# Two transformer layers on Trainium2: the last eight states of a selective scan in two passes over halves of the tokens

## The chip, the cores and the metric

The kernel runs on all eight cores of one Trainium2 chip. Each core computes one of eight batch elements with the same program; nothing passes between cores. The metric is the device time of the slowest core in microseconds, as the median of several runs. A core has five engines with queues of their own that run in order: TensorE (PE; its weight loads are shown as PEld), VectorE (DVE), ScalarE (ACT), GpSimd (POOL) and SyncE (SP), which issues most of the DMAs. They wait for one another by semaphores. PSUM, into which TensorE writes, has eight banks of 128 x 512 floats.

## What is computed

For 1024 tokens of 256 channels, two layers with a norm, a modulation and a gate around each part: layer 0 is attention and a small feed-forward, layer 1 is a selective scan (512 channels, 16 states) and a feed-forward of 1024 hidden units, whose butterfly factors are folded into its weights. The change concerns layer 1:

```python
xr, z = split(x @ W_in.T);  xs = silu(conv(xr) + conv_b)
dt = softplus(dt_r @ W_dt.T + b_dt);  dt_r, b_sel, c_sel = split(xs @ W_x.T)
def step(h, inp):                                  # over the tokens
    h = exp(dt_t * a_diag) * h + (dt_t * x_t) * b_t
    y = einsum('bds,bs->bd', h, c_t) + D * x_t
x = x + ga * ((y * silu(z)) @ W_out.T)
h = layernorm(x) * (1 + cb) + sb
x = x + gb * (butterfly(gelu(butterfly(h @ W_exp))) @ W_con + biases)
```

## The kernel before

Tokens are tiled by 128 (`NT` = 8 tiles, two halves of `TH` = 4), inner channels by 128 (`DTL` = 4 tiles). The norms, projections and the convolution that lead to the scan run half by half, under the attention. Their order on each engine is written out: every part is a generator that yields a due time and then issues its instructions, and `advance` (L449) always takes the part with the least due time. The times only make an order; in the run each engine works down its queue. Two parts of the first and two of the second half of the gates `z` (`gate_of_x`, L1662) lie among them: the first half's four products are due at 90, 94, 98 and 102; the second half's four come behind all of this, ahead of the first turns of the scan. ScalarE copies each out of PSUM (`keep_z`, L877) and turns all eight by Silu behind the scan (L936).

The scan has channels on partitions and tokens along the row. It goes state by state (16), and in each state over four channel tiles, each of 1024 tokens, in a ring:
- GpSimd makes the drive, delta times x times the state's row of B (L728), four slots ahead; SP loads the rows of B, spread over all partitions (L582), two in turn.
- ScalarE makes the decay, an exponential, into two pairs of PSUM banks (L923).
- VectorE scans (L1314), the decay from PSUM and the drive from SBUF, into eight state slots.
- TensorE turns the four tiles of a state, so that tokens are on partitions: eight tiles of 128 tokens, four turns each (L1751), into banks 0 and 1.
- The turned states, times C, are added up. Of the eight token tiles VectorE adds the even ones into `y_s` (`add_y`, L1302). ScalarE scales the odd ones by C (L910); TensorE sums tiles 1 and 5 in banks 2 and 3 (L1729), GpSimd adds 3 and 7 into `y_s` (L717).

On VectorE the two additions of a state lie between the scans of the next. Behind the last state comes the tail, for all eight token tiles: the gate product on VectorE (L1339), its turn on TensorE (L1766), ScalarE's copy (L942), the projection (L1776), the residual addition (L1076) and the norm's statistics. Then `norm_half` for each half (VectorE from L1202, ScalarE L815, TensorE's turns L1558, ScalarE L823), the up product (L1791, eight tiles of 128 hidden units a half, over four banks), GELU (L956), GpSimd's addition of the biases (L738), the down product (L1801, per token tile), the last residual addition and the store. A product of floats is two records in the trace.

## Time and profile before

| | us |
|---|---|
| median of 3 runs (lowest, highest) | 641.27 (639.88, 642.2) |
| the profiled execution | 635.61 |
| its span, first to last instruction of the slowest core | 633.8 |
| spans of the eight cores | 629.4 to 633.8 |

The span of the profiled execution is 1.8 us shorter than its time; that execution was 5.66 us shorter than the median. All rows below are of its slowest core, with times from the span's start. The mean granted clock of TensorE was 0.911 of 2.4 GHz on that core. From the first scan at 360.55 us to the last at 538.50 us is 28% of the span, and from the end of the last scan to the end 93 us.

### The profile page before, as it was taken

What the parts mean: (1) busy time and instruction counts of PE and PEld (TensorE: products, weight loads), DVE (VectorE), ACT (ScalarE), POOL (GpSimd) and SP (SyncE); (2) the same over time, 40 slices, a digit from 0 to 9 for tenths busy, and PEclk for the clock granted to TensorE, in tenths of its full rate; (3) what the DMA queues carried; (4) which work ended last, traced back from release to release, by engine and by line L of the source; (5) the groups of instructions that cost most, each with busy time, mean ns of one, the idle gap of its engine ahead of it and who ended that gap; (6) DMA issues with size and microseconds to landing.
All of it is one profiled execution on the core that took longest, in us unless ns stands there. A gap on an engine that the chain in (4) does not pass through costs nothing.

```text
span 633.8 us, 9291 instructions; the slowest of 8 cores (629.4 to 633.8 us)
## 1 busy us (share of the span) xinstructions
PE 511.9 (81%) x3700; PEld 331.6 (52%) x3700; DVE 432.4 (68%) x708; ACT 285.7 (45%) x362; POOL 296.3 (47%) x210
## 2 busy tenths in 40 slices
PE   2999288999989999998998958566666666789997
PEld 2845165555545777664443335434444444475486
DVE  3247468698989414558755899999999999462011
ACT  0313011344333768654654455665556655545400
POOL 1000013399999301001000699999999999202000
PEclk9889678699989999998998667998888888998999
DMA  8955477000000000000001101100111110000001
GB/s 219 305 130 170 156 206 220 3 3 4 1 3 2 4 3 2 2 1 2 2 0 36 66 34 34 67 33 37 63 35 51 49 34 1 1 1 1 0 18 50
DMA packets 19681, 32.44 MB, mean 51 GB/s; under 512 B 4051, under 2 KB 12755, under 8 KB 19635
## 3 DMA queue, kind: packets, MB, share of 16 engines
q1 hardware_dynamic: 18406, 30.73, 15.8%
q10 hardware_dynamic: 1232, 1.12, 0.5%
q8 instruction: 29, 0.48, 0.3%
q14 instruction: 14, 0.11, 0.1%
HBM read 24.25 MB, written 1.21 MB: 40 GB/s over the span
## 4 chain that ended last, share of the span: by engine, by line
PE 47%; DVE 20%; POOL 13%; issue 11%; DMA 4%; ACT 4%; SPq 1%; DVEq 0%; ACTq 0%; POOLq 0%
POOL arena L728 10%; DVE slots L1153 6%; PE PS L1548 5%; PE PS L1801 4%; PE PS L1505 4%; PE PS L1791 4%; PE PS L1518 4%; PE PS L1416 3%; DVE arena L1314 3%; POOL arena L717 3%; PE PS L1375 3%; PE PS L1776 2%; DVE arena L1302 2%; DMA arena<-arena 2%; DMA arena<-in_WqT 2%
## 5 line engine op out<-in xcount | busy, mean ns | idle before, releaser
L728 POOL TENSOR_TENSOR arena<-arena 128x1024 f32<-128x1024 f32 x64 | 149.6, 2363 | 54.7 <-DMA arena<-b_d 48.7
L1751 PE MATMUL PS<-ident,arena 128*128 128x128 f32 x448 | 80.2, 312 | 66.0 <-DVE arena L1302 57.4
L1314 DVE TENSOR_TENSOR_SCAN arena<-PS,arena 128x1024 f32<-128x1024 f32 x56 | 126.9, 2272 | 2.8 <-ACT PS L923 2.8
L1751 PEld LDWEIGHTS PS<-ident,arena 128*128 128x128 f32 x448 | 59.2, 160 | 103.8 <-DVE arena L1302 43.6
L1153 DVE TENSOR_REDUCE slots<-PS 128x1 f32<-128x512 f32 (+3 forms) x152 | 93.2, 658 | 26.5 <-PE PS L1508 24.6
L896 ACT ACTIVATE arena<-PS 128x1024 f32<-128x1024 f32 x72 | 73.5, 1024 | 68.4 <-PE PS L1518 53.1
L923 ACT ACTIVATE PS<-arena,a_neg 128x1024 f32<-128x1024 f32 x64 | 71.3, 1115 | 8.4 <-DVE arena L1314 7.0
L1505 PE MATMUL PS<-arena 96*128 96x512 bf16 (+3 forms) x192 | 60.1, 351 | 5.5 <-DVE n_pieces L1168 2.7
L1518 PE MATMUL PS<-arena 99*128 99x128 bf16 x576 | 56.8, 222 | 0.4 <-ACT arena L896 0.4
L1548 PE MATMUL PS<-arena 128*32 128x128 f32 x1152 | 51.7, 283 | 0.0
L1302 DVE SCALAR_TENSOR_TENSOR arena<-PS,c_t,arena 128x512 f32<-128x512 f32 x64 | 46.1, 721 | 4.8 <-PE PS L1751 4.8
L1518 PEld LDWEIGHTS PS<-arena 99*128 99x128 bf16 x576 | 41.8, 99 | 13.4 <-issue 6.9
L1076 DVE TENSOR_TENSOR X<-X,PS 128x256 f32<-128x256 f32 x16 | 6.7, 420 | 57.3 <-PE PS L1801 48.3
L700 POOL TENSOR_TENSOR X<-X,bias_out 128x1024 f32<-128x1024 f32 x2 | 4.7, 2358 | 83.3 <-ACT hT L823 83.3
L910 ACT ACTIVATE diag_w<-PS,c_t 128x512 f32<-128x512 f32 x32 | 21.9, 686 | 37.8 <-PE PS L1751 37.8
L910 ACT ACTIVATE z_first<-PS,c_t 128x512 f32<-128x512 f32 x32 | 21.9, 686 | 31.1 <-PE PS L1751 31.1
L1548 PEld LDWEIGHTS PS<-arena 128*32 128x32 f32 x1152 | 25.7, 109 | 16.4 <-issue 12.0
L670 POOL TENSOR_TENSOR w_c<-w_c,sin 128x512 f32<-128x512 f32 x1 | 1.3, 1262 | 68.6 <-DVE sin L1020 68.6
L1505 PEld LDWEIGHTS PS<-arena 96*128 96x128 bf16 x192 | 19.6, 103 | 25.3 <-DVE slots L1153 15.1
L1791 PE MATMUL PS<-hT,w_exp 128*128 128x512 f32 x64 | 27.8, 592 | 0.0
L1801 PE MATMUL PS<-w_con,arena 128*128 128x256 f32 x128 | 27.8, 379 | 0.0
L1508 PE MATMUL PS<-mask_qk,identb 128*128 128x128 bf16 x128 | 27.6, 239 | 0.0
(236 smaller groups left out, 930.0 us busy)
## 6 DMA issues: line engine op xcount, KB each, us to landing
arena<-b_d SPq DMA_DIRECT2D x16, 512.0 KB, 3.8
arena<-arena SPq DMA_DIRECT2D x22, 256.0 KB
z_first<-in_x SPq DMA_DIRECT2D x2, 512.0 KB, 8.4
arena<-in_WqT SPq DMA_DIRECT2D x1, 1024.0 KB, 11.7
arena<-in_WkT SPq DMA_DIRECT2D x1, 1024.0 KB, 14.9
w_in<-in_WvT SPq DMA_DIRECT2D x1, 1024.0 KB, 16.2
X<-in_L_ffn_W_expT SPq DMA_DIRECT2D x1, 1024.0 KB, 8.7
w_con<-in_L_ffn_W_con SPq DMA_DIRECT2D x1, 1024.0 KB, 8.7
```

The costliest lines, as they stand in the source:

```text
L728: u_ready.step(pool.tensor_tensor(u_r[n % URING], dtx[:, d], bb[(s + 1) % 2], ALU.mult))
L896: ins = A(pT[g % P_RING], PS[:, 2 * (g % 2):2 * (g % 2) + 2, :].rearrange("p a n -> p (a n)"), ACT.Exp, scale=SCALE)
L923: a_ready.step(A(a_psum[n % 2], dt_t[:, d], ACT.Exp, scale=a_neg[:, s:s + 1]))
L1153: smax_read.step(V.tensor_reduce(slots[:, h * NT + q:(h + heads - 1) * NT + q + 1:NT, a // HALF:a // HALF + 1], parts, AX_X, ALU.max))
L1302: y_added.step(V.scalar_tensor_tensor(out=y_s[:, i], in0=whole(TURN_BANKS[i % 2]), scalar=c_t[:, i, s:s + 1], in1=y_s[:, i], op0=ALU.mult, ...
L1314: h_ready.step(V.tensor_tensor_scan(h_r[n % HRING], a_psum[n % 2], u_r[n % URING], 0.0, ALU.mult, ALU.add))
L1505: last = mm(PS[:, bank, at:end], q_st[0:KROWS, h + i, q * P:(q + 1) * P], k_st[0:KROWS, h + i, a:z], start=True, stop=not diag)
L1518: last = mm(o, k_st[0:NEAR, h, k * P:(k + 1) * P], q_st[0:NEAR, h, q * P:(q + 1) * P], start=True, stop=k < q)
L1548: last = mm(PS[r:r + 32, 4, (q % 4) * P:(q % 4 + 1) * P], v_flat[:, v:v + 32], pT[(n // PER_CHUNK) % P_RING][:, (n % PER_CHUNK) * P:(n % P ...
L1751: last = tr(PS[:, TURN_BANKS[n % len(TURN_BANKS)], d * P:(d + 1) * P], h_r[(s * DTL + d) % HRING][:, i * P:(i + 1) * P], ident[:, :])
L1791: last = mm(PS[:, n % 4, :], w_exp[:, k, f * P:(f + 1) * P], hT[:, k, g * HALF:(g + 1) * HALF], start=(k == 0), stop=(k == CT - 1))
L1801: last = mm(PS[:, 4 + i % 4, 0:C], gl[:, f, i * P:(i + 1) * P], w_con[:, f, :], start=(f == 0), stop=(f == FT - 1))
```

## The change

The first eight states stay as they are. The last eight run twice: all eight over the first 512 tokens, then all eight over the last 512, each tile starting from the last column that the first pass left (ScalarE copies these 32 columns, `h_last`). So the scan has 24 passes and 96 tiles, 32 full and 64 half. A half decay takes one bank of a ring of three (4, 5, 6), so that bank 7, and bank 2 once its sum is read, are free for the first half's tail. That tail (gate product, projection, norm, feed-forward, addition) gets due times under the second pass, on all engines; the second half's tail follows the scan as before, with the same four banks for its products. Scan, turns, additions and tail are now all parts with due times, by a full tile of 3.0 and a half tile of 1.6.

The gates change too. The first half's products are due at 80 to 92 instead of 90 to 102, the second half's at 112 to 118 among the convolution and the x projection of the second half; ScalarE applies Silu at once as it reads them, so the eight Silus behind the scan and the copies go. SP stores the output instead of ScalarE. Several buffers move (the normed rows into `w_in1`, the GELU's rows of the first half into `dt_t` and `dtx`, gate products into `z_first`, `w_v` and `w_c`).

The diff, cut to the scan and the tail:

```diff
+    SPLIT = 8
+    PASSES = [(s, None) for s in range(S - SPLIT)] + [(s, h) for h in range(NH) for s in range(S - SPLIT, S)]
+    SPLIT_AT, TILES = (S - SPLIT) * DTL, len(PASSES) * DTL
+    FULL_US, HALF_US = 3.0, 1.6
+    def at_tile(n):
+        return FULL_US * min(n, SPLIT_AT) + HALF_US * max(n - SPLIT_AT, 0)
+    def turn_time(r, i):
+        return at_tile((r + 1) * DTL) + 0.05 + SPAN[r] * (i - tiles_of(r)[0]) / len(tiles_of(r))
+    def a_banks(n):
+        if n < SPLIT_AT:
+            return ((4, 5), (6, 7))[n % 2]
+        return ((4, 5, 6)[(n - SPLIT_AT) % 3],)
+    Z_BANKS, Z_PLACE = ((2, 3), (6, 7)), ((80, 4), (112, 2))
+    LN_BANKS = {1: FRONT, 2: FRONT, 3: ((7, 2), (6, 7))}
+    GT_BANKS, OUT_BANKS, F_BANKS, DOWN2_BANKS = ((7,), (6, 7)), ((2,), (4, 5)), ((7, 2), (0, 1, 2, 3)), ((7, 2), (4, 5, 6, 7))
+        def after_scan(h, us):
+            return at_tile((len(PASSES) - SPLIT * (1 - h)) * DTL) + us
...
@@ on GpSimd
+            def drives():
+                for n in range(TILES):
+                    yield at_tile(max(n - URING, 0))
...
+                    u_ready.step(pool.tensor_tensor(drive(n), dtx[:, d, pass_cols(r)], rows, ALU.mult))
+            def last_part(h):
+                yield after_scan(h, 20)
+                wait(ln_hT[3][h], CT)
...
-                z_kept.step(A(z_tiles[i], whole(Z_BANKS[i // TH][i % 2]), ACT.Copy))
+                    z_ready.step(A(z_tiles[n], whole(Z_BANKS[h][i % 2]), ACT.Silu))
...
@@ on ScalarE
+            def decays():
+                for n in range(TILES):
+                    yield at_tile(n - 1 if n < SPLIT_AT else n - 2) + 0.02
...
+            def last_states():
+                for m in range(SPLIT * DTL):
+                    n = SPLIT_AT + m
+                    yield at_tile(n + 1) + 0.1
+                    wait(h_ready, n + 1)
+                    h_kept.step(A(h_last[:, m:m + 1], state(n)[:, HALF - 1:HALF], ACT.Copy))
+            def last_part(h):
+                for i in range(TH):
+                    yield after_scan(h, 6.2 + 1.3 * i)
...
+                yield after_scan(h, 17)
+                norm_odd(3, h)
+                yield after_scan(h, 19)
+                norm_turned(3, h)
+                for f in range(FT):
+                    yield after_scan(h, 24.5 + 4.2 * (f // 2))
+                    if h == 0 and f == 0:
+                        wait(u_ready, S * DTL)
+                    wait(f_psum[h], f + 1)
+                    f_ready[h].step(A(gl[h][f], whole(F_BANKS[h][f % len(F_BANKS[h])]), ACT.Gelu, bias=gelu_b[:, f:f + 1]))
...
@@ on VectorE
+            def scans():
+                for n in range(TILES):
+                    yield at_tile(n)
...
+                    first, kept = 0.0, n - HRING - SPLIT_AT
+                    if PASSES[r][1] == 1:
+                        m = n - SPLIT_AT - SPLIT * DTL
+                        first, kept = h_last[:, m:m + 1], max(kept, m)
+                    if kept >= 0:
+                        wait(h_kept, min(kept + 1, SPLIT * DTL))
+                    h_ready.step(V.tensor_tensor_scan(state(n), decay(n), drive(n), first, ALU.mult, ALU.add))
+            def added_states():
+                for m, (r, i) in enumerate(EVEN):
+                    yield at_tile(tile_of(r, i) + DTL) + 0.1
...
+            def last_part(h):
+                for i in range(TH):
+                    yield after_scan(h, 5 + 1.3 * i)
...
+                    yg_ready.step(V.tensor_tensor(yg[n % 2], y, z_tiles[n], ALU.mult))
+                for i in range(TH):
+                    yield after_scan(h, 8.8 + 1.3 * i)
+                    add_residuals(h, 0, i, OUT_BANKS[h][i % len(OUT_BANKS[h])])
+                yield after_scan(h, 14)
+                norm_half(3, h)
+                for i in range(TH):
+                    yield after_scan(h, 43 + 4 * i)
+                    wait(x_biased1, h + 1)
+                    add_residuals(h, 1, i, DOWN2_BANKS[h][i % len(DOWN2_BANKS[h])])
...
@@ on TensorE
+            def last_part(h):
+                turns, outs, ups, downs = GT_BANKS[h], OUT_BANKS[h], F_BANKS[h], DOWN2_BANKS[h]
+                for i in range(TH + 2):
+                    yield after_scan(h, 5.6 + 1.3 * i)
...
+                yield after_scan(h, 17.5)
+                norm_half(3, h)
+                for f in range(FT):
+                    yield after_scan(h, 20.5 + 2.1 * f)
...
+                    if f >= len(ups):
+                        wait(f_ready[h], f + 1 - len(ups))
...
+                for i in range(TH):
+                    yield after_scan(h, 39 + 4 * i)
...
+                    for f in range(FT):
+                        if f == FT // 2:
+                            yield after_scan(h, 41 + 4 * i)
+                        last = mm(PS[:, downs[i % len(downs)], 0:C], gl[h][f][:, i * P:(i + 1) * P], w_con[:, f, :],
+                                  start=(f == 0), stop=(f == FT - 1))
...
+            advance(due([turned_states(), summed_states()] + [last_part(h) for h in range(NH)]), DONE - 1)
```

## Rows read from the trace of the kernel before

**Rows 1.** Windows: us, busy us (instructions) by engine, PEclk, DMA, GB/s.

```profile
450.00:541.00 91.00, 56.49 (x288) 37.63 (x288) 91.00 (x65) 54.78 (x65) 88.91 (x47) 0.91 0.10 35
...
574.00:603.00 29.00, 29.00 (x76) 13.53 (x75) 4.31 (x23) 12.46 (x20) 3.45 (x2) 0.99 0.00 0
```

**Rows 2.** Groups by line, 380 to 634 us; last two: whole span.

```profile
L728 POOL TENSOR_TENSOR arena<-arena 128x1024 f32<-128x1024 f32 x54 | 126.4, 2366 | 0.9 <-DVE arena L1314 0.9
L1314 DVE TENSOR_TENSOR_SCAN arena<-PS,arena 128x1024 f32<-128x1024 f32 x49 | 111.3, 2272 | 0.2 <-ACT PS L923 0.2
L910 ACT ACTIVATE z_first<-PS,c_t 128x512 f32<-128x512 f32 x31 | 21.3, 686 | 30.0 <-PE PS L1751 30.0
L1339 DVE TENSOR_TENSOR arena<-arena,low_w 128x512 f32<-128x512 f32 x2 | 1.4, 693 | 4.2 <-ACT low_w L936 4.2
L1076 DVE TENSOR_TENSOR X<-X,PS 128x256 f32<-128x256 f32 x16 | 6.7, 420 | 57.3 <-PE PS L1801 48.3 <-PE PS L1776 9.0
L876 ACT ACTIVATE a_neg<-a_neg 128x16 f32<-128x16 f32 x1 | 0.2, 215 | 0.0
arena<-b_d SPq DMA_DIRECT2D x16, 512.0 KB, 3.8
```

**Rows 3.** Timeline of the scan, VectorE and GpSimd: start us, us, instruction.

```profile
449.40 4.69 POOL L728 TENSOR_TENSOR arena<-arena 128x1024 f32<-128x1024 f32 x2
449.83 0.72 DVE L1302 SCALAR_TENSOR_TENSOR arena<-PS,c_t,arena 128x512 f32<-128x512 f32 x1
450.47 2.27 DVE L1314 TENSOR_TENSOR_SCAN arena<-PS,arena 128x1024 f32<-128x1024 f32 x1
454.03 1.29 POOL L717 TENSOR_TENSOR arena<-arena,z_first 128x512 f32<-128x512 f32 x1
...
538.50 2.27 DVE L1314 TENSOR_TENSOR_SCAN cos<-PS,arena 128x1024 f32<-128x1024 f32 x1
```

**Rows 4.** Chain of waits that ended last, behind the scan: start us, us, what.

```profile
542.18 0.86 PE PS L1729 x2
...
550.85 0.70 DVE arena L1339
...
554.93 0.44 PE PS L1766 x4
555.37 1.73 PE PS L1776 x8
...
566.56 0.29 DVE mv L1202 x4
...
574.60 5.15 PE PS L1791 x12
...
602.94 27.64 PE PS L1801 x128
```

**Rows 5.** Ahead of the scan: TensorE's timeline, then windows of the stretch.

```profile
340.43 1.10 PE L1642 MATMUL PS<-arena,w_x 128*96 128x512 f32 x2 [1.19 <-ACT arena L859]
...
354.73 5.98 PE L1671 MATMUL PS<-w_in,hT 128*128 128x512 f32 x8
...
324.00:341.00 17.00, 14.65 (x51) 6.82 (x50) 11.28 (x16) 8.50 (x12) 0.00 (x0) 1.00 0.01 1
...
344.00:358.00 14.00, 14.00 (x31) 6.36 (x31) 10.99 (x9) 2.75 (x4) 7.49 (x4) 0.50 0.24 75
```

**Rows 6.** Timeline of a delta product beside the drives of GpSimd.

```profile
348.44 2.34 POOL L728 TENSOR_TENSOR arena<-arena 128x1024 f32<-128x1024 f32 x1 [48.65 <-DMA arena<-b_d]
348.56 2.77 DVE L1266 TENSOR_TENSOR arena<-arena 128x512 f32<-128x512 f32 x1 [2.03 <-ACT arena L867]
...
351.47 2.34 POOL L728 TENSOR_TENSOR arena<-arena 128x1024 f32<-128x1024 f32 x1 [0.69 <-DVE arena L1266]
```

**Rows 7.** ScalarE timeline behind the scan: a copy, then a table load.

```profile
571.24 1.45 ACT L823 ACTIVATE hT<-PS,mod_b 128x512 f32<-128x512 f32 x2 [0.55 <-PE PS L1558]
...
572.70 1.28 ACT L956 ACT_TABLE_LOAD   x1
```

452 lines of the change are left out of this document (204 added, 248 removed).

## The prediction, made before the change was timed

> **What bounds the kernel now.** The windows come first. From 450 to 541 us, the second half of the scan, VectorE is busy all the time and GpSimd for 88.9 of 91 us, TensorE for 56.5 at a mean granted clock of 0.91; from 574 to 603 TensorE works without a break and VectorE for 4.3 of 29 us [rows 1]. So two stages with opposite limits follow one another, and the change lays part of the second beside part of the first.
>
> The groups by line give the prices [rows 2]. In the timeline 31 tiles take 88.03 us, 450.47 to 538.50, so 2.84 each: the weighted addition counts 0.64 (449.83 to 450.47), the scan the other 2.20; each record overlaps the next by 0.07 [rows 3]. A state has four tiles, so 11.36 us on VectorE; GpSimd needs four drives and two additions, 4 x 2.31 + 2 x 1.23 = 11.7 (two drives from 449.40 to 454.03 [rows 3]; an addition is 1.29), and starts four tiles ahead. The chain of waits after the scan is almost all TensorE: projection 1.73 us and four turns 0.44 for a tile of 128 tokens, up product 0.43 a record (64 records), down product 27.64 for 128 records [rows 4].
>
> **The price of a half tile.** No row has a scan over 512 tokens. A VectorE operation of 512 elements takes 693 ns, one of 256 takes 420 [rows 2]: 1.07 ns an element and 0.15 fixed. A scan of 1024 takes 2272, so 2.07 ns an element, and 512 take 1.21, less 0.07 of overlap: 1.14. Bounds are 1.10 (half of 2.20) and 1.27; I take 1.15. GpSimd's half drive has the shape of its addition: 1.29 [rows 3], 1.23 without the overlap. ScalarE's half decay is priced as its 512-wide scaling, 0.69, 0.61 apart [rows 2].
>
> A half pass (four half scans, two additions) then costs VectorE 4 x 1.15 + 2 x 0.64 = 5.9 us, GpSimd 5 x 1.23 = 6.15, ScalarE 6 x 0.61 = 3.7, TensorE 16 turns (1.76), one sum of 0.86 [rows 4] and a gap of 0.25: 2.9. Two half passes make 11.8 for the 11.36 of a full state. GpSimd is slower by 0.25 a pass, 2 us in eight, and lives on its lead, so VectorE sets the pace. Of the 32 added copies of a last column four fall to a first-half pass; at 0.22 each, a tiny ScalarE operation [rows 2], they fit into its 2.2 us of slack. SP issues 24 loads of B rows instead of 16 and waits for the drives of the pass before last; a load landed in 3.8 us [rows 2] and GpSimd needs 6.15 for a pass, so it is hidden. The output stores go from ScalarE's queue to SP's behind these loads, which are long issued by then: no cost.
>
> **What moves ahead of the scan.** The four gate products of the second half leave the scan's start, where they were hidden (the first 8 records in 5.98 us, while VectorE and GpSimd made delta products and drives [rows 5, 6]), and go between the convolution's products; their 6.9 us at full clock (16 records of 0.43) are priced there. By the order of due times two stand ahead of the last convolution product and two between the second and third product of the x projection. Some 2 to 3 of the 6.9 fill time in which TensorE is idle (2.35 of the 17 us from 324 to 341), so the last x projection, at 340.43, comes about 4 us later, and behind it the copy, the B rows' way through memory and the first drive, at 348.44, move with it [rows 5, 6]. Against this, three of the eight delta-times-x products waited for a drive: started 0.12 us after it, one took 2.77 us instead of 0.69 [rows 2, 6]. TensorE ran at clock 0.50 from 344 to 358 after its waits, and at 1.00 before [rows 5]. Filled waits may keep it at 1.00, and then most of these products are over before the later first drive and the loop drive, product, drive (3.03 us a round, 348.44 to 351.47 [rows 6]) falls away. So the scan starts between 1.5 us earlier and 5 later; I take 1.5 later. The first half's gate products only change places among other TensorE work, and Silu instead of a copy costs the same beside a table that is loaded there anyway. The eight Silus behind the scan, before the first gate at 550.85, go.
>
> **First pass.** Full scan number 32 starts at 450.47 [rows 3]. With 1.5 us of shift, eight half passes and two additions left from the last full state, 8 x 5.9 + 1.3 = 48.3, the second pass begins at 500.3.
>
> **Second pass.** It carries half of the tail. Its own need is 47 us on VectorE, 49 on GpSimd, 30 on ScalarE, 23 on TensorE. The tail's half adds to VectorE 4 gate products (2.6), 4 residual additions and their statistics (3.3), the norm chain (3.6), 0.8 of final additions: 10.3; to TensorE 8.7 of projection with turns, 0.9 of norm turns, 13.75 up, some 12 down: 35; to ScalarE 16 us, of which 8 table loads, since GELU pairs stand between exponentials; 2.35 to GpSimd. No engine is over 62 us, but each runs a fixed order, and the load comes in turns. I walk the orders by the due times:
> - The first half pass with two gates: 5.9 + 1.3 + 0.7 of waiting for a drive: 7.9.
> - Projection. One bank takes the turned gate and one the product, so product, addition and next product alternate, and VectorE's additions stand in its queue between scans: it waits for TensorE four times (1.4, 1.7, 0, 1.6), and the scans wait behind. 11.5 of its own work and 4.7: 16.2.
> - Norm and first two up products: VectorE has a pass and the chain, 5.9 + 3.6 + 1.2, then TensorE 0.5 of turns, 3.4 of products, 1.8 of turns and sum and the last GELU's 1.1: 17.5; plus 2.2, because TensorE has little to do for 9 us and comes back at clock 0.50, as in [rows 5]: 19.7.
> - Six more up products. Two banks, so each pair waits for the GELUs of the pair before. ScalarE per pair: two loads of 1.28 [rows 7], two GELUs 1.2, 2.6 decays, 1.3 scalings, 0.2 lost overlap: 6.3; the first of three pairs 7.2: 19.6 altogether, where VectorE alone would need 11.6. The row shows a load that begins where the copy before it ends (571.24 + 1.45) and no gap. The Trainium skill ("ScalarE: Activation LUTs", "What ACT_TABLE_LOAD costs") counts about 1.38 us of draining beside each load of 1.28. No row here shows that; by it three pairs would take 8.3 us longer and the sum below would be 646. I go by the row. ScalarE also waits, ahead of the first GELU, for the 64 drives up to the end of the first pass, which are done.
> - From the seventh GELU to the last scan: one GELU 0.6, five half down products 8.7, and 5.6 of turns, sums and their waits: 14.9.
>
> Sum 78.3. Bounds: 62 if the queues never wait for each other, 92 if the 35 us of TensorE and the norm chain stood bare beside VectorE's own. The norm chain beside drives has no row here: between 0 and five drives of 1.23, 6.2 us; I took 1.2, because a slowed scan leaves GpSimd idle with its ring full.
>
> **Behind the last scan.** Left-over down products and the last turns up to the first gate: 7.1 (before: from 540.77 to 550.85, 10.1 us [rows 3, 4], with Silu's table and the first Silus in them). Then 2.1 to the projection, 4 x 1.73 + 2 x 0.44 + 0.4, 1.4 for addition and statistics, 6.1 from norm to turned rows (566.56 to 572.69 [rows 4, 7]), 2.2 for the clock, 13.75 up, 1.1 for the last GELU, 13.8 down, 3.2 to the end: 51.9. Before it was 83 from the same point.
>
> 500.3 + 78.3 + 7.1 + 51.9 = 637.6 against a span of 633.8. The profiled execution took 635.61; the median of runs, 641.27, is 1.009 times that. (637.6 + 1.8) x 1.009 = **645 us**. Anything within 0.3%, 1.9 us, is no change that can be measured.
>
> **Rivals.** *The cover holds.* If the half passes give way more loosely than my walk, because TensorE takes its pieces in the gaps of 3 us that every half pass leaves, the second pass takes 63 and the left-overs 4: 619 span, **627 us**. For it: no engine is over 62 us, and TensorE was idle for 34.5 of 91 us [rows 1]. Against it: the alternation through single banks. It decides where the second pass is below 73 us; there the change is faster. This is the case on the other side. Chance 0.35.
>
> *Dear table switches.* If a change of table between two functions stops ScalarE for as long again as the load itself, which the one switch from Softplus to the exponential, off any full queue, could hide, a pair takes 6.3 + 2.6 us, three pairs 7.7 more; the decays queue behind it and VectorE behind them. With a scan start at its late end, 3.5 more: 648.8 span, **656 us**. The rows of [rows 7] speak against it. The Trainium skill ("ScalarE: Activation LUTs", "What ACT_TABLE_LOAD costs") states such a draining; of what it states the trace shows only the 1.28. Chance 0.12.
>
> *The scan start alone.* Clock 0.50 at the delta products: 3.5 later, **649 us**. Chance 0.08. *The order doesn't overlap* is excluded: the due times put six of eight half down products ahead of the last scan in TensorE's one queue.
>
> My forecast has 0.45, with a range of its own of 637 to 653. From these: faster 0.33 + 0.075, same 0.02 + 0.095 + 0.01, slower the rest. The range 622 to 658 reaches from the loose case to the dear one.
>
> **What would show it.** Eight loads of 1.28 between exponentials; scans some 1.45 us apart in the first pass and about 2.4 in the second; VectorE waiting for turns and residual products; the first scan within 362 +- 3; last scan to end near 59 us. Wrong if the second pass is near 60, if the first half's products run on behind it, or if half scans take over 1.3.

## The result, and the profile after

| | before | after |
|---|---|---|
| median of 4 runs (lowest, highest), us | 640.58 (639.77, 642.2) | 662.87 (660.03, 663.38) |
| the profiled execution | 635.61 | 663.38 |
| spans of the eight cores | 629.4 to 633.8 | 649.4 to 661.6 |

The change made the kernel slower: ratio 1.0347, 95% interval 1.0313 to 1.0380. The slowest core sets the time (span, granted clock). That it lies 12 us behind the fastest is not new: in the executions of the kernel before that were timed beside the experiments, the spans of the eight cores spread by 5 to 16 us.

```profile
core 1: 661.6 us, clock 0.892
```

The rows of after are of core 1 where no other is named. Windows first (columns as in [rows 1]): a stretch ahead of the scan, the first pass, the second pass, the tail.

```profile
326.00:342.00 16.00, 16.00 (x40) 8.55 (x39) 4.94 (x8) 4.29 (x6) 0.00 (x0) 0.50 0.00 0
...
465.00:517.00 52.00, 35.59 (x163) 22.65 (x162) 47.61 (x50) 36.73 (x82) 48.45 (x41) 0.84 0.13 41
518.00:600.00 82.00, 63.50 (x271) 41.84 (x270) 59.51 (x82) 48.32 (x70) 48.71 (x38) 0.90 0.08 23
601.00:661.00 60.00, 48.65 (x191) 33.62 (x189) 12.82 (x40) 13.78 (x20) 5.22 (x3) 0.91 0.04 14
```

In the second pass, 518 to 600, no engine is full: TensorE has 63.5 of 82 us, VectorE 59.5. In [rows 1] VectorE was busy all of 91 us. The groups by line of both passes, 465 to 600, give the new prices that [rows 2] could not show:

```profile
L790 POOL TENSOR_TENSOR arena<-arena 128x512 f32<-128x512 f32 x61 | 76.8, 1279 | 30.5 <-DVE arena L1376 18.8 <-DVE cos L1376 11.8
...
L1376 DVE TENSOR_TENSOR_SCAN arena<-PS,h_last,arena 128x512 f32<-128x512 f32 x28 | 35.2, 1271 | 4.5 <-ACT PS L984 2.6 <-PE PS L1800 1.8
L1376 DVE TENSOR_TENSOR_SCAN arena<-PS,arena 128x512 f32<-128x512 f32 x28 | 33.0, 1206 | 1.8 <-PE PS L1800 1.8
...
L1386 DVE SCALAR_TENSOR_TENSOR arena<-PS,c_t,arena 128x512 f32<-128x512 f32 x34 | 24.9, 733 | 15.7 <-PE PS L1800 15.6
```

A half scan takes 1.21 us, 1.27 with a pointer to the last column; a drive 1.26 (76.8/61); the prices were right. Last, the chain of waits behind the scan, against [rows 4]: the same TensorE chain, now for one half: projection, up product, down product.

```profile
611.38 1.73 PE PS L1837 x8
...
626.80 16.68 PE PS L1849 x32
...
644.33 14.07 PE PS L1862 x64
```

From the timelines of VectorE of all eight cores I take the starts of the stages (mean over the cores, us). "Full" is from the first scan to the first half scan, the tail from the end of the last scan to the end; e1 to e18 are the experiments below. In the profiled executions of e2, e3 and e4 cores 4 to 7 ran at a lower clock (0.85 to 0.90), as happens in some executions of the kernel before too, so their first scan is that of cores 0 to 3 alone, and the ratios below leave the executions that it made slow out.

| | first scan (range) | full | first pass | second pass | tail |
|---|---|---|---|---|---|
| before | 358.6 (356.6 to 360.6) | 179.6 (16 states) | | | 93.3 |
| after | 364.3 (360.7 to 372.5) | 92.6 (8) | 51.1 | 84.3 | 60.5 |
| e1 before + gates | 365.6 (360.7 to 370.4) | 179.7 | | | 90.1 |
| e2 gates back | 357.0 (353.1 to 359.8) | 92.8 | 51.2 | 85.2 | 60.1 |
| e3 tail behind | 365.7 (361.3 to 370.6) | 92.6 | 51.4 | 50.5 | 111.9 |
| e4 no table switch | 365.4 (360.7 to 371.0) | 92.3 | 51.4 | 80.6 | 61.0 |
| e5 first gates at 90 | 359.9 (357.1 to 362.5) | 92.6 | 50.8 | 85.2 | 60.1 |
| e6 filler | 366.8 (362.2 to 373.1) | 92.5 | 51.2 | 84.8 | 60.2 |
| e7 downs later | 359.5 (356.5 to 365.2) | 92.9 | 51.7 | 83.8 | 58.4 |
| e8 Silu early | 361.0 (356.6 to 365.0) | 179.5 | | | 91.7 |
| e9 stretched | 358.0 (349.9 to 364.0) | 92.4 | 51.2 | 79.6 | 60.4 |
| e10 e4 + e7 | 358.9 (355.3 to 362.3) | 92.6 | 52.1 | 79.9 | 57.2 |
| e11 two banks | 357.4 (353.1 to 363.2) | 92.7 | 64.1 | 83.4 | 59.7 |
| e12 four states | 358.4 (354.8 to 361.9) | 140.4 (12) | 24.7 | 40.5 | 71.9 |
| e14 four, sums later | 356.1 (352.2 to 361.8) | 134.7 (12) | 24.5 | 40.2 | 73.7 |
| e15 six, sums later | 357.3 (352.9 to 360.6) | 111.8 (10) | 36.1 | 51.2 | 73.5 |
| e16 e5, sums later | 362.3 (358.1 to 369.5) | 89.1 | 48.0 | 85.0 | 61.5 |
| e17 as e8 | 359.7 (356.0 to 363.7) | 179.7 | | | 91.2 |
| e18 as e15 | 357.6 (350.6 to 365.6) | 111.8 (10) | 36.2 | 51.2 | 72.9 |

**Where the time went**, as means: the tail gave 93.3 - 60.5 = 32.8 us. The second pass takes 84.3 with the first half's tail under it and 50.5 without (e3): 33.8. So the cover, the work of the scan that now lies beside that half of the tail, brought nothing. On top come the two bare passes, 51.1 + 50.5 against 89.8 for eight full states of before (179.6/2): 11.8; the eight full states, 2.8; the start of the scan, 5.7. Together 33.8 + 11.8 + 2.8 + 5.7 - 32.8 = 21.3, the difference of the mean spans (652.9 and 631.6).

### The profile page after: what moved, and what is told of

The parts are those of the page before. It is cut to its first block, busy times and chain, and to the rows that moved or that the text cites. A ratio compares the mean times of both kernels' runs of the same rounds, so it can differ in the third digit from the quotient of the medians.

```text
span 661.6 us, 9697 instructions; the slowest of 8 cores (649.4 to 661.6 us)
## 1 busy us (share of the span) xinstructions
PE 524.7 (79%) x3700; PEld 339.2 (51%) x3700; DVE 435.1 (66%) x740; ACT 301.3 (46%) x425; POOL 303.2 (46%) x242
## 3 DMA queue, kind: packets, MB, share of 16 engines
HBM read 24.25 MB, written 1.21 MB: 38 GB/s over the span
## 4 chain that ended last, share of the span: by engine, by line
PE 52%; DVE 23%; issue 9%; ACT 5%; DMA 4%; SPq 3%; POOL 2%; DVEq 0%; POOLq 0%; ACTq 0%
DVE arena L1376 6%; DVE slots L1218 5%; PE PS L1615 5%; PE PS L1849 4%; PE PS L1862 4%; PE PS L1572 4%; PE PS L1800 4%; PE PS L1585 4%; DVE arena L1386 3%; PE PS L1700 3%; PE PS L1812 3%; SPq L578 2%; PE PS L1837 2%; PE PS L1442 2%; POOL arena L790 2%
## 5 line engine op out<-in xcount | busy, mean ns | idle before, releaser
L790 POOL TENSOR_TENSOR arena<-arena 128x512 f32<-128x512 f32 (+1 forms) x96 | 156.1, 1646 | 94.8 <-DMA arena<-b_d 63.2
L1218 DVE TENSOR_REDUCE slots<-PS 128x1 f32<-128x512 f32 (+3 forms) x152 | 93.3, 657 | 28.2 <-PE PS L1575 25.2
L1800 PEld LDWEIGHTS PS<-ident,arena 128*128 128x128 f32 x448 | 61.5, 162 | 95.8 <-issue 43.8
L965 ACT ACTIVATE arena<-PS 128x1024 f32<-128x1024 f32 x72 | 73.5, 1024 | 67.0 <-PE PS L1585 50.8
L1376 DVE TENSOR_TENSOR_SCAN arena<-PS,arena 128x1024 f32<-128x1024 f32 (+1 forms) x56 | 96.3, 1741 | 5.9 <-PE PS L1800 3.3
L984 ACT ACTIVATE PS<-arena,a_neg 128x512 f32<-128x512 f32 (+1 forms) x96 | 79.2, 830 | 25.8 <-DVE arena L1376 24.3
L1376 DVE TENSOR_TENSOR_SCAN arena<-PS,h_last,arena 128x512 f32<-128x512 f32 x28 | 35.2, 1271 | 4.5 <-ACT PS L984 2.6
L1849 PE MATMUL PS<-hT,w_exp 128*128 128x512 f32 x64 | 33.7, 673 | 5.4 <-ACT hT L894 2.7
L997 ACT ACTIVATE diag_w<-PS,c_t 128x512 f32<-128x512 f32 x32 | 21.8, 680 | 25.4 <-PE PS L1800 25.3
L1572 PEld LDWEIGHTS PS<-arena 96*128 96x128 bf16 x192 | 19.7, 103 | 24.0 <-DVE slots L1218 14.9
L1862 PE MATMUL PS<-w_con,arena 128*128 128x256 f32 x128 | 29.2, 380 | 0.9 <-ACT arena L1025 0.9
```

The costliest lines, as they stand in the source:

```text
L790: u_ready.step(pool.tensor_tensor(drive(n), dtx[:, d, pass_cols(r)], rows, ALU.mult))
L965: ins = A(pT[g % P_RING], PS[:, 2 * (g % 2):2 * (g % 2) + 2, :].rearrange("p a n -> p (a n)"), ACT.Exp, scale=SCALE)
L984: a_ready.step(A(decay(n), dt_t[:, d, pass_cols(r)], ACT.Exp, scale=a_neg[:, PASSES[r][0]:PASSES[r][0] + 1]))
L1218: smax_read.step(V.tensor_reduce(slots[:, h * NT + q:(h + heads - 1) * NT + q + 1:NT, a // HALF:a // HALF + 1], parts, AX_X, ALU.max))
L1376: h_ready.step(V.tensor_tensor_scan(state(n), decay(n), drive(n), first, ALU.mult, ALU.add))
L1572: last = mm(PS[:, bank, at:end], q_st[0:KROWS, h + i, q * P:(q + 1) * P], k_st[0:KROWS, h + i, a:z], start=True, stop=not diag)
```

## Experiments

Each is given with its median and its ratio to the kernel before, timed beside it on the same chip, with the 95% interval; medians of different chips differ by up to 1.4% (before: 637.33 to 645.93). The diffs are cut to the lines that matter.

**The gates ahead of the scan: e1, e2, e5, e6.** e1 is the kernel before with only the change of the gates; e2 is the changed kernel with the gates of before (its first half through Silu at once, the second half's four Silus behind the last decay).

```diff
# e1, on the kernel before; e2 is the reverse on the changed one
-    Z_BANKS, Z_PLACE, Z_STEP = ((2, 3), (0, 1)), 90, 4
+    Z_BANKS, Z_PLACE = ((2, 3), (6, 7)), ((80, 4), (112, 2))
...
# e5, on the changed kernel
-    Z_BANKS, Z_PLACE = ((2, 3), (6, 7)), ((80, 4), (112, 2))
+    Z_BANKS, Z_PLACE = ((2, 3), (6, 7)), ((90, 4), (112, 2))
# e6, on the changed kernel: TensorE only
+            def filler():
+                for i in range(TH):
+                    yield 96 + 2 * i
+                    wait(z_ready, TH)
+                    for k in range(CT):
+                        mm(whole(Z_BANKS[0][i % 2]), hT[:, k, i * P:(i + 1) * P], w_in1[:, k, DI:2 * DI],
+                           start=(k == 0), stop=(k == CT - 1))
...
```

e1. 

> The kernel before with only the change of the gates (first half's products due at 80 to 92, second half's at 112 to 118, Silu at once, no Silus behind the scan). Theory 'gap': taking the products out of TensorE's waits under the second half's norm lets its granted clock fall to 0.50 near 320 to 345 us on some cores, the delta products come later there, first scan at 361 to 372 by core (before 357 to 361), and the time is 644 to 650 (3 us are saved behind the scan). Rival 'only queue order': no clock effect, first scan within 2 us of before on every core, 637 to 640. Rival 'chance': the late scan start of the changed kernel was one execution's accident, and some core of before shows it as often; then 638 to 641 as well, but with a spread of the first scan by core of under 5 us.

e2. 

> The changed kernel with the gates' products back where the kernel before has them (first half due at 90 to 102, second half at the scan's start, copied, its four Silus behind the last decay). Theory 'gap': first scan back at 357 to 361 on all cores, the spread of spans by core falls from 12 us to under 6, time 662 - 10 = 650 to 654. Rival: the late start comes from something else in the changed front (SP's or GpSimd's new order), first scan stays at 361 to 372 and the time at 660 to 664.

e5. 

> The changed kernel with one number put back: the first half's gate products due at 90 to 102 again instead of 80 to 92; the second half's stay at 112 to 118. Theory 'gap': it is the first half's products that covered TensorE's wait in the second half's norm; with them back the first scan starts at 357 to 362 on undisturbed cores (changed kernel 361 to 372) and the time falls by 5 to 9, to 654 to 658. Rival 'the second half's products': they stand in front of the x projection and cost their 6.9 us there whatever the first half's do; first scan stays at 361 to 370 and the time at 659 to 664.

e6. 

> The changed kernel with eight more products on TensorE, due at 96 to 102, whose results nobody reads (6.9 us of added work at full clock). Theory 'gap': more work makes it faster, because the clock no longer falls in the wait: first scan back to 357 to 363, 655 to 659. Rival 'queue order': the added 6.9 us delay the second half by 0 to 6.9 us more, first scan at 363 to 375, 662 to 668.

e1: 649.07 us, ratio 1.0061 (0.9999 to 1.0124); first scan 7 us later, tail 3.2 shorter; the interval just reaches 1. e2: 658.03, 1.0173 (1.0077 to 1.0270); first scan back. So the late start belongs to the gates. (The spread of the spans, which I expected to fall under 6 us, was 7.7 or more in every execution, as much as that of before beside it; it tells nothing of the gates.) e5: 654.49, 1.0238 (1.0198 to 1.0278): one number put back returns 4.4 of the 5.7 us; over the four executions of each, on different chips, the mean span falls from 654.4 to 648.2. e6: 662.01, 1.0352 (1.0298 to 1.0406): no gain. TensorE's timeline of after shows why:

```profile
305.67 0.70 PE L1674 MATMUL PS<-arena,diag_w 128*128 128x256 f32 x2 [1.22 <-ACT arena L916]
306.21 1.88 PE L1741 MATMUL PS<-w_in,hT 128*128 128x512 f32 x4
...
309.80 1.88 PE L1741 MATMUL PS<-w_in,hT 128*128 128x512 f32 x4
...
314.10 1.88 PE L1741 MATMUL PS<-w_in,hT 128*128 128x512 f32 x4
...
317.20 1.14 PE L1681 MATMUL PS<-ffn_rows,arena 64*128 64x256 f32 x8
...
325.05 2.07 PE L1719 MATMUL PS<-arena,w_dt 64*128 64x512 f32 x2 [1.55 <-DVE c_t L1322]
...
327.96 1.91 PE L1625 MATMUL PS<-ident,z_first 128*128 128x128 f32 x8
...
332.72 0.85 PE L1697 MATMUL PS<-hT,w_in 128*128 128x3 f32 x4
333.43 3.76 PE L1700 MATMUL PS<-hT,w_in 128*128 128x512 f32 x4
...
346.60 0.50 PE L1697 MATMUL PS<-hT,w_in 128*128 128x3 f32 x4
```

L1674 is the accumulation of layer 0's feed-forward for the second half, 20 records on which its norm, and so the x projection, wait. Three gate products (L1741) at earlier due times stand among them, and the accumulation's output product (L1681) comes 11.53 us after the first L1674. Then TensorE has little left to do (5.28 of the 8 us from 318 to 326): the granted clock falls, and the norm's turns (L1625) and the x products (L1697, L1700) run at half of full clock, 3.76 instead of 1.96. The same lines of e5 (core 1):

```profile
306.72 3.17 PE L1674 MATMUL PS<-arena,diag_w 128*128 128x256 f32 x12 [1.22 <-ACT arena L916]
...
310.58 1.89 PE L1674 MATMUL PS<-arena,diag_w 128*128 128x256 f32 x8
312.30 1.88 PE L1741 MATMUL PS<-w_in,hT 128*128 128x512 f32 x4
...
314.97 1.14 PE L1681 MATMUL PS<-ffn_rows,arena 64*128 64x256 f32 x8
...
324.38 1.88 PE L1741 MATMUL PS<-w_in,hT 128*128 128x512 f32 x4
326.09 1.04 PE L1625 MATMUL PS<-ident,z_first 128*128 128x128 f32 x8
...
329.32 1.96 PE L1700 MATMUL PS<-hT,w_in 128*128 128x512 f32 x4
...
336.64 0.50 PE L1697 MATMUL PS<-hT,w_in 128*128 128x3 f32 x4
```

Here one gate product stands among them, L1681 comes after 8.25 us, another gate product fills the wait ahead of the norm (TensorE is busy for 6.92 of the 8 us), and the x products run at 1.96. The first scans of core 1 lie 10 us apart (372.5 and 362.5): 3.3 are the place in the queue, and 8.1 the clock, from the norm's first turn to the third x product (18.64 us against 10.55); 1.4 go the other way.

The timelines of the other cores say how much of the mean is which. The 11.53 and 8.25 us are the same on all eight cores. With the gates of before (e2), all eight take 53.9 to 57.8 us from the first L1674 to the first scan, as before does (53.8 to 57.9); after takes 58.7 to 66.8. The clock costs 8.1 us on core 1, 4.6 on core 0 and only 0.5 to 0.7 on the other six, 2.0 as a mean. So in the mean of the cores the place in the queue (3.3) counts for more than the clock; on the slowest core it is the other way round. The second half's products bring the last x projection 4.1 us later behind the norm in e5 than in before, and the delta products then give 3.7 back, at a mean granted clock of 0.87 instead of 0.66. From the first L1674 to the first scan that leaves 0.4 us in e5, and 2.2 in e16, which has the same front; each is one execution.

e6 parts place and clock. In its window the clock is at 1.00, where after had 0.50:

```profile
326.00:342.00 16.00, 16.00 (x58) 7.82 (x57) 5.59 (x15) 5.47 (x9) 0.00 (x0) 1.00 0.00 0
```

Yet the added products (5.32 + 1.88 us) themselves stand ahead of the norm's turns, which come 14.6 us behind L1681 on all eight cores instead of 10.0 to 10.8, so its gain is spent. Both of e6's theories hold in part: a start as early as in e5 needs the products that fill the wait, and at the right place.

**What the cover costs: e3, e4, e7, e10, e11, e9.**

```diff
# e3, on the changed kernel: the first half's tail due behind the second pass
-            return at_tile((len(PASSES) - SPLIT * (1 - h)) * DTL) + us
+            return at_tile(TILES) + 100 * h + us
...
# e4 on the changed kernel, and e10 on e7: no GELU in the first half
-                    f_ready[h].step(A(gl[h][f], whole(F_BANKS[h][f % len(F_BANKS[h])]), ACT.Gelu, bias=gelu_b[:, f:f + 1]))
+                    f_ready[h].step(A(gl[h][f], whole(F_BANKS[h][f % len(F_BANKS[h])]),
+                                     (ACT.Exp, ACT.Gelu)[h], bias=gelu_b[:, f:f + 1]))
...
# e7, on e2: token tiles 2 and 3 of the first half's down product (banks 0, 1)
-                    yield after_scan(h, 39 + 4 * i)
+                    late = h == 0 and i >= 2
+                    yield after_scan(1, 17 + 0.1 * i) if late else after_scan(h, 39 + 4 * i)
...
# e11, on e7
-        return ((4, 5, 6)[(n - SPLIT_AT) % 3],)
+        return ((4, 5)[(n - SPLIT_AT) % 2],)
...
+    GT_BANKS, OUT_BANKS, F_BANKS, DOWN2_BANKS = ((7,), (6, 7)), ((2, 6), (4, 5)), ((7, 2, 6), (2, 3, 0, 1)), ((7, 2, 0, 1), (4, 5, 6, 7))
...
# e9, on e7: every due time of the first half's tail up to GELU times 1.25, its down products 8.5 later
+    STRETCH = (1.25, 1.0)
...
-                    yield after_scan(h, 20.5 + 2.1 * f)
+                    yield after_scan(h, STRETCH[h] * (20.5 + 2.1 * f))
...
```

e3. 

> The changed kernel with the first half's tail due behind the second pass: nothing but the scan runs in it. Theory 'the tail's queue entries hold the scans': the second pass falls from 83 us to what its own work needs, 48 to 51 (VectorE 47, GpSimd 49), and the total rises to 705 to 725, since two tails of 57 to 60 us stand one after the other. Rival 'the half tiles themselves': pointers to the last columns, half clock and shared banks keep the second pass above 60 even alone.

683.27 us in one run. The bare second pass takes 50.5: the half tiles are not what fills it. Its window (core 2) shows VectorE and GpSimd as the bounds:

```profile
504.00:554.00 50.00, 32.57 (x144) 20.99 (x144) 47.88 (x49) 30.34 (x47) 46.06 (x38) 0.83 0.11 32
```

The total rose less than I expected, by 20 and not by 42 to 62: alone the first half's tail takes 111.9 - 60.5 = 51.4. In the kernel before the second half adds only 32.8 to the first, because there one half's norm lies under the other's products. Its tail (core 2) shows it; TensorE is busy for 85 of 92 us:

```profile
539.00:631.00 92.00, 85.06 (x347) 58.91 (x344) 25.07 (x78) 30.56 (x47) 8.50 (x5) 0.98 0.03 10
```

The overlap of the halves thus hid 18.6 us before. The split hides 51.4 - 33.8 = 17.6 under the second pass and gives up that overlap.

e4. 

> The changed kernel with Exp in the place of GELU in the first half's feed-forward, so that ScalarE loads no table in the second pass (leaves the first half's GELU out). Theory 'ScalarE sets the pace of the up products': 8 loads of 1.28 go, three pairs shorten by 2 to 2.6 us each, second pass 83 to 75 to 77, time 654 to 657. Rival 'dear switches' (a drain beside each load): second pass 66 to 70, 646 to 650. Rival 'banks and TensorE': pairs stay at 6.4 to 7.6, time within 2 us of the changed kernel.

e7. 

> The changed kernel with the gates back as in e2 and half of the first half's down products (two of four token tiles, 6.9 us) moved from the end of the second pass into the second half's norm behind the scan, where TensorE waits some 5 us. Theory 'TensorE is the bound from the first up product on': second pass 83 to 76 to 78, last scan to end 61 to 60 to 63, time 650 to 653 where e2 gave 655.5 in its middle run. Rival 'the waits are in the projection and norm': second pass stays above 81 and the moved products cost the tail 2 to 7, 656 to 661.

e10. 

> e7 with Exp in the place of the first half's GELU as in e4 (leaves the first half's GELU out): both suspected limits of the up products eased at once. e4 alone took 3 us off the second pass (83 to 79.9), e7 alone nothing. Theory 'two limits of nearly the same size stand side by side (ScalarE with its loads, TensorE with up and down products)': together 6 to 9 us off, second pass 74 to 77. Rival 'neither bounds it, the projection and the order do': 79 to 80 again.

e4: 662.02, 1.0268 (1.0161 to 1.0375); second pass 3.7 shorter as a mean, on a chip where before took 645.93. These means need care, because the length of the second pass goes by core: on cores 0, 1 and 4 of after its first half pass takes 7.6 us at a granted clock of 1.00 and the whole 83.1; on the other five the first half pass takes 11.2 to 11.4 at 0.75 to 0.93, and the whole 83.9 to 85.9. Like with like, e4 gains 3.1 us (83.1 to 79.9, 85.9 to 82.7), all of it in the fifth and sixth half pass, where most of the GELUs lie. No expectation named 80 to 81; it lies nearest to the rival "banks and TensorE", and a drain at every load, which would have given 66 to 70, is out.

e7: 652.66, 1.0195 (1.0151 to 1.0239); second pass 83.8, on the single cores 82.8 to 85.8 where e2 has 82.9 to 85.9, tail 1.7 shorter: the rival on the second pass, though the moved products cost the tail nothing.

e10: 646.02, 1.0153 (1.0113 to 1.0193); 79.9, again the rival. One core of e10 shows what the clock is worth here: on core 7, where the second half pass, the projection, ran at 1.00, the second pass took 76.5; on the five cores that had 0.83 there, 79.8. In the stretch of the up products ScalarE is the full engine in after (core 2):

```profile
555.00:570.00 15.00, 11.98 (x45) 6.21 (x44) 9.41 (x10) 14.00 (x18) 11.02 (x9) 1.00 0.10 35
```

and with Exp in the place of GELU TensorE takes its place (e4, core 2):

```profile
560.00:575.00 15.00, 13.92 (x54) 7.37 (x53) 11.50 (x12) 10.10 (x18) 10.41 (x10) 1.00 0.13 35
```

e11. 

> e7 with half decays in a ring of two banks (4, 5) and bank 6 given to the first half's tail: projection alternates over banks 2 and 6, up products over 7, 2 and 6. Theory 'single banks': the waits of the residual additions for TensorE (4.1 us in e7) fall to 1 to 2 and GELU pairs loosen, second pass 83 to 78 to 80. Rival 'ring of three needed': decays come late behind each scan, VectorE waits for ScalarE by 0.1 to 0.3 a tile, second pass 84 to 90 and the first pass above 51.

665.16, 1.0428 (1.0382 to 1.0474): the second pass doesn't move (83.4), and the first rises to 64.1. The rival had the first pass rising, but by 13 us, more than it allowed, and in another way: on core 1 VectorE waits there 14.5 us for TensorE's turns (10.0 and 4.5 in the table of waits), not for decays. The decays wait 25.4 us for scans (18.8 and 6.6); in ScalarE's one queue they hold the scalings behind them, and TensorE's sum, with the turns behind it, waits for a scaling (waits of 449 to 513: us, times, longest):

```profile
PE PS L1836 <- ACT diag_w L1007: 13.8, 7, 3.1
```

e9. 

> e7 with the due times of the first half's tail, from the gate products to GELU, times 1.25 (GELU pairs 5.25 apart instead of 4.2); instructions and banks the same. Theory 'the fixed order pins the scan': in e7 14.5 us of the second pass come after the last GELU and hold nothing but scan and four pieces of down product, because the order lets the scan run only so far ahead; with the tail spread over more half passes the second pass falls from 83 to 74 to 78, time 644 to 648. Rival 'each wait simply moves along': the same waits stand between other scans, second pass 81 to 85, 651 to 655.

649.28, 1.0194 (1.0162 to 1.0226): 76.6 to 81.5, mean 79.6, between the two. The spread of due times gives 4 us of the second pass without any change of work, and 2.0 of them come back in the tail (60.4 against 58.4 in e7). The order is part of the cause; how much of it isn't shown, because the clock moved too: 76.6 to 76.9 on the three cores with 1.00 through the first two half passes, 81.1 to 81.5 on the five with less.

**The Silus: e8.** The kernel before, with the first half's gates through Silu at once and this:

```diff
-            for m in range(S * DTL - BEHIND, S * DTL):
-                scale_states(m)
             act.wait_ge(a_ready.sem, a_ready.at(S * DTL))
...
+            for i in range(TH, NT):
+                z_ready.step(A(z_tiles[i], z_tiles[i], ACT.Silu))
+            for m in range(S * DTL - BEHIND, S * DTL):
+                scale_states(m)
```

e8. 

> The kernel before with the first half's gates through Silu at once (in place of the copy) and the second half's four Silus right behind the last decay instead of behind the last scaling; nothing else. Theory: of the 10.1 us from the last scan to the first gate, 3 to 4 are the table and the first Silus, so last scan to end 93 to 90, time 2 to 4 us less than before (0.994 to 0.997). Rival: the four Silus with their table hold the scaling of the last states by as much, no difference (0.999 to 1.002).

640.44, 1.0009 (0.9983 to 1.0034). The tail fell by 1.6 as a mean; the time did not, within what this can tell.

**A smaller split: e12, e14, e15, and e16.** In e12 four states run twice; under the second pass lie only gate, projection and norm, and the first half's up and down products run behind the last scan beside the second half's chain. e15 has six states.

```diff
# e12, on e2 (e15: SPLIT = 6, ROOM = (3.2, 1.3))
+    SPLIT = 4
+    ROOM = (2.2, 1.3)
...
-                    yield after_scan(h, 20.5 + 2.1 * f)
+                    yield after_scan(1, 28 + 2.1 * f if h else 0.8 + 1.6 * f)
...
-                    yield after_scan(h, 39 + 4 * i)
+                    yield after_scan(1, 46 + 4 * i if h else 13.6 + 3.2 * i)
...
# e14, e15, and e16 on e5: TensorE's sums
-                    yield turn_time(r, i) + 1.6
+                    yield turn_time(r, i) + 3.4
```

e12. 

> A version built on what the runs showed: only the last four states run in two passes, gates as in e2, and of the first half's tail only gate, projection and norm lie under the second pass; its up products, GELUs and down products run behind the last scan, while the second half goes through gate, projection and norm (as the two halves overlap in the kernel before). No table switch between exponentials. Worked out for an undisturbed core with a first scan at 357: 12 full states 136.3, first pass 26.7, second 25.4 + 9.5 + 4 to 8 of waits = 39 to 43, tail 66 to 72 (TensorE's 55 for both feed-forwards, 9 for the projection, gaps): spans 625 to 636, time 634 to 645. Theory: it beats the changed kernel by 20 and is within 1% of before. Rival 'the second half's chain is not hidden under the first half's products': tail 76 to 84, time 645 to 655.

644.58, 1.0086 (1.0055 to 1.0118): the theory holds, tail 71.9, second pass 40.5; but twelve full states took 140.4, not 136.3.

e14. 

> e12 with one number changed: TensorE's sums of scaled states due 3.4 instead of 1.6 after their turn, so that they stand behind the last turn of a state and not in front of it. In e12 the twelve full states took 140.1 to 140.7 us from the first scan, where before's pace gives 135 (48 tiles of 2.81); every second state the first scan waited 1.0 us for the last turn of the state before last. Theory 'the sum in front of the last turn': the wait goes, 135 to 137, time 639 to 641, ratio to before 1.000 to 1.004. Rival: the turn is late for another reason (the bank's reader), 139 to 141 again, ratio 1.007 to 1.010.

e16. 

> e5 (the changed kernel with the first half's gate products due at 90) with only the sums 3.4 instead of 1.6 after their turn. Theory 'the sum in front of the last turn': the eight full states fall from 92 to 93 to 89.5 to 90.5, the passes change by under 1, time 651 to 653. Rival: full states stay at 92 to 93, 654 to 656.

e15. 

> e14 with six states in two passes and the first half's projection spread over more of the second pass (3.2 instead of 2.2 between token tiles). By the terms measured: 10 full states 113 to 115, first pass 6 x 6.2 = 37, second pass 37 + 9.5 of VectorE's own + 2 to 6 of waits = 49 to 53, tail 70 to 72: 270 to 276 behind the first scan, where before took 272.6. Theory: within 0.5% of before on either side. Rival 'each half state costs more than its cover brings': 278 to 284, ratio 1.01 to 1.02.

e16: 649.46, 1.0161 (1.0121 to 1.0201): full states 92.6 to 89.1, a little more than expected, and the first pass 50.8 to 48.0, which the expectation didn't foresee. The cause was the sum's place. TensorE's timeline of e5 (core 1): turns, the sum (L1812, 1.92), then the last turn of the state:

```profile
404.59 0.85 PE L1800 MATMUL PS<-ident,arena 128*128 128x128 f32 x4 [1.77 <-DVE arena L1386]
405.24 1.92 PE L1812 MATMUL PS<-z_first,ident 128*128 128x512 f32 x2
406.94 1.58 PE L1800 MATMUL PS<-ident,arena 128*128 128x128 f32 x7
```

VectorE's addition ends at 407.28 and the next scan waits for that last turn until 408.14:

```profile
406.56 0.72 DVE L1386 SCALAR_TENSOR_TENSOR arena<-PS,c_t,arena 128x512 f32<-128x512 f32 x1
408.14 2.29 DVE L1376 TENSOR_TENSOR_SCAN arena<-PS,arena 128x1024 f32<-128x1024 f32 x1 [0.86 <-PE PS L1800]
```

In e16 both turns stand ahead of the sum, and the scan waits for nothing (VectorE, then TensorE):

```profile
406.68 2.27 DVE L1376 TENSOR_TENSOR_SCAN arena<-PS,arena 128x1024 f32<-128x1024 f32 x1
```

```profile
404.06 1.94 PE L1800 MATMUL PS<-ident,arena 128*128 128x128 f32 x8 [1.78 <-DVE arena L1386]
405.80 1.54 PE L1812 MATMUL PS<-z_first,ident 128*128 128x512 f32 x2
```

e14: 637.21, 0.9957 (0.9939 to 0.9974), below the 1.000 to 1.004 that I expected; the full states fell from 140.4 to 134.7. e15: 637.20, 0.9953 (0.9931 to 0.9974). Both beat the kernel before, by 0.4 to 0.5%. The windows of e15's second pass and tail (core 2): VectorE full, then TensorE full, as in [rows 1], only with other shares:

```profile
509.00:559.00 50.00, 33.92 (x164) 25.56 (x164) 48.50 (x69) 28.52 (x46) 38.19 (x30) 0.83 0.07 22
560.00:632.00 72.00, 67.97 (x266) 46.80 (x266) 13.74 (x43) 18.61 (x29) 4.89 (x3) 1.00 0.04 15
```

But behind the first scan their stages add up to 273.1 and 272.6, where before has 179.6 + 93.3 = 272.9, so the stages don't explain the gain; their first scans lie 1.3 to 2.5 us earlier, with the front of e12, which starts as before does (358.4). e17 and e18 put it to the test with e8 and e15 on one chip.

e17. 

> e8 once more (before with the gates' Silus moved, no split), on the same chip as e18. If the front and the Silus are what made e14 and e15 faster than before, it is at 0.994 to 0.998 here as well; if the split is, it is at 0.999 to 1.002 as e8 was.

e18. 

> e15 once more (six states in two passes, first half's products behind the scan, sums later). If its gain repeats: 0.993 to 0.998. The stages behind the first scan add up to 272.5 us in e15 and to 272.9 in before, so by them alone it is 0.998 to 1.001; a gain of more must come from the start of the scan or from the spread over the cores.

e17: 637.12, 0.9976 (0.9958 to 0.9994). e18: 636.72, 0.9966 (0.9952 to 0.9981). The intervals overlap almost wholly: moving the Silus alone gives about as much as the best split found here (and e8, the same kernel as e17, gave 1.0009 on another chip, so that 0.2 to 0.3% is what one such comparison can tell). Whether the split adds its 0.1% stays open.

## Why the prediction was wrong

Direction right (slower, the more likely side by 0.47 to 0.40), size far off: 645 against 662.87, outside the range. The sum of 637.6 for the span against 661.6 on core 1, term by term, with the mean of the cores beside it:

| term | predicted | core 1 | mean | what the runs say |
|---|---|---|---|---|
| shift of the first scan (from 360.55; mean from 358.6) | +1.5 | +11.9 | +5.7 | e1, e2, e5, e6 |
| eight full states | 89.9 | 92.8 | 92.6 | e16: 89.1 |
| first pass | 48.3 | 52.2 | 51.1 | e16: 48.0 |
| second pass | 78.3 | 83.1 | 84.3 | e4, e7, e9, e10, e11 |
| left-overs and tail | 59.0 | 61.0 | 60.5 | |

Every term came out dearer. On core 1 the start of the scan is the largest part of the miss (10.4 of 24.0), in the mean the second pass (6.0). The first step below is the one that carried the time out of the range: with it put right alone (e5) the kernel takes 654.49, inside 622 to 658. The direction, at 0.47 hardly a call, came out on grounds that the forecast gave: the cover costs nearly what it saves (31.3 against 34.3 in its terms, 33.8 against 32.8 measured), and the passes and the start add to it.

- **The step that failed** is the sentence that the first half's gate products "only change places among other TensorE work", at no cost. It gave no reason. The first half's products cost 4.4 us as a mean and 10 on the slowest core: they stood among the accumulation that the norm waits for (3.3), and were missing from the wait that they had filled, where the clock then fell (0.5 to 8.1 by core). The second half's products, on which I spent the working, came out as that working has them: the last x projection 4.1 us later (about 4 predicted), most of it given back at the delta products by a higher clock (0.4 to 2.2 left, 1.5 predicted). [Rows 5] shows a granted clock of 0.50 only from 344 us on; I looked there, and not at what the products that were taken away had covered some 20 us before.
- **Full states and first pass**: priced by engine, and by engine they were right (89.1 and 48.0 in e16). That the sums were moved from the next state to ahead of the last turn is in the diff's order, and I took those eight states over unread: 2.9 and 3.9 us on core 1.
- **Second pass**: the walk through the queues was the right kind of sum. Core 1 took 26.2 us to the last residual addition (517.50 to 543.65; 24.1 predicted), 22.4 to the end of the second GELU (19.7), 20.1 for six more (19.6), 14.5 to the end (14.9). What is short lies in the first two stages. In the first, TensorE comes back from a wait at half clock, and the first projection takes 3.62 us instead of 1.73. In the second the first up product does the same (3.64 for four records instead of 1.72), but that the walk had allowed for; what it left out is ScalarE's queue: the half of the norm's rows that ScalarE makes (L886) stands behind a decay that waits 4.4 us for a scan, so TensorE's turns wait 2.3 us for it. ScalarE's row, then TensorE's:

```profile
551.81 0.69 ACT L984 ACTIVATE PS<-arena,a_neg 128x512 f32<-128x512 f32 x1 [4.43 <-DVE arena L1376]
```

```profile
529.70 3.62 PE L1837 MATMUL PS<-w_out,w_v 128*128 128x256 f32 x8
...
553.08 1.11 PE L1625 MATMUL PS<-ident,w_in 128*128 128x128 f32 x6 [2.32 <-ACT w_in L886]
...
557.15 3.64 PE L1849 MATMUL PS<-hT,w_exp 128*128 128x512 f32 x4 [1.20 <-ACT hT L894]
```

The waits on VectorE are those named (sums of 518 to 600: us, times, longest; then its timeline of the projection):

```profile
DVE arena L1386 <- PE PS L1800: 12.3, 6, 4.1
...
DVE X L1141 <- PE PS L1837: 5.3, 3, 2.8
```

```profile
523.52 1.08 DVE L1405 TENSOR_TENSOR z_first<-arena,low_w 128x512 f32<-128x512 f32 x1
524.52 0.68 DVE L1405 TENSOR_TENSOR z_first<-PS,low_w 128x512 f32<-128x512 f32 x1
...
529.85 0.66 DVE L1405 TENSOR_TENSOR z_first<-arena,w_qk 128x512 f32<-128x512 f32 x1
533.35 0.42 DVE L1141 TENSOR_TENSOR X<-X,PS 128x256 f32<-128x256 f32 x1 [2.84 <-PE PS L1837]
```

The runs bound this stage but don't take it apart: without the loads it is 3.1 us shorter (e4), with the projection at full clock 3.3 more (core 7 of e10), and which part of the rest is order stays open (e9).

- **The cover holds** (0.35, second pass below 73) fell: nothing that I eased with eight states brought it under 76 on any core. Its tail, 55.9 us, was nearer to the 61.0 measured than its second pass, 63, to the 83.1. TensorE's gaps were counted right and are no use to a queue in which scan and tail wait for each other. What I would add to it now: the half that leaves the tail takes 51.4 us alone (e3), but had cost only 32.8 there.
- **Dear table switches** (0.12) fell too, although its 656 lies nearest to the measured time; that is chance. Eight loads are there, and the row shows a load that begins 0.02 us after the GELUs end, with the exponentials 0.01 behind it:

```profile
572.07 1.27 ACT L1025 ACTIVATE arena<-PS,gelu_b 128x512 f32<-128x512 f32 x2
573.36 1.28 ACT L984 ACT_TABLE_LOAD   x1
574.65 1.30 ACT L984 ACTIVATE PS<-arena,a_neg 128x512 f32<-128x512 f32 x2
```

The Trainium skill ("ScalarE: Activation LUTs", "What ACT_TABLE_LOAD costs") counts about 1.38 us of draining beside each load; the trace of this kernel doesn't show it, and e4, without any load, gained 3.1 us where eight loads alone are 10.2.
- **The scan start alone** (0.08) had the right stage, a third of the size (3.5 of 10.4 us) and the wrong place: it has clock 0.50 at the delta products, where after ran at 0.82 to 0.96 (before 0.54 to 1.00). The clock fell ahead of them, at the norm's turns and the x products, and the place in the queue wasn't in it.
- **Slips in the sums**, all small: 7.2 and two pairs of 6.3 make 19.8, not 19.6; six of the eight half down products are 10.4 us, not "some 12"; and the lower bound of 62 isn't worked out (the largest engine sum listed is TensorE's 23 + 35 = 58).

## What to carry to other kernels

Before work is moved under another stage, ask what it was hiding where it lies: here one half of the tail cost 33 us because the other half covered it, and 34 under the scan. When a diff moves "harmless" products, list the waits that they filled and the accumulation that they now stand in, and read every core: here the same change cost 0.5 us of clock on some and 8.1 on one. A rewritten order has a price of its own even where no work changes; compare the unchanged stage first.

## What the runs showed of the hardware that was not expected

- With work added on TensorE ahead of them (e6), the stretch from the norm's turns to the third x product ran at a granted clock of 1.00 on all eight cores, where after had 0.53 to 0.94, and products of 3.76 us took 1.96.
- The same second pass took 83.1 us on the three cores of after whose granted clock in its first half pass was 1.00, and 85.9 on the three that had 0.75 to 0.76.
- A gate product reading two SBUF tiles took 1.08 and 1.77 us beside GpSimd's drives (523.52 and 526.96) and 0.66 with GpSimd idle for all but its end (529.85); the one that reads PSUM took 0.68 beside them (524.52). The Trainium skill ("SBUF — State Buffer", "Who interferes with whom") says that a VectorE instruction with two SBUF inputs contends with a GpSimd instruction that reads SBUF; these rows agree.
- A half scan with its start read from a column takes 0.06 us longer than one with a constant (1.27 and 1.21).
